# Cross attention's inputs fetched during the recurrence, and the recurrence without its products of zeros

**Trace summary.** One profiled execution on the slowest core, in us unless ns is written; L12 is line 12 of the kernel. 1 busy time (PEld: TensorE's weight loads), 2 busy tenths in 40 slices (PEclk: granted clock), 3 DMA queues, 4 the chain that ended last, 5 costly groups with the idle time before them and its releaser, 6 DMA issues. The chain is left out here.

```text
span 733.8 us, 10810 instructions; the slowest of 8 cores (726.8 to 733.8 us)
## 1 busy us (share of the span) xinstructions
PE 611.7 (83%) x3708; PEld 435.5 (59%) x3708; DVE 404.4 (55%) x1272; ACT 279.3 (38%) x790; POOL 212.4 (29%) x343
## 2 busy tenths in 40 slices
PE   2999998777888878987668979699787896299997
PEld 1777775545646646755455545588545553277775
DVE  3686666578787798679323575311364673332222
ACT  1665564514613723533305566311061662111110
POOL 0133445855676597252010660000101000000000
PEclk9999998698577798578695798799868999599999
DMA  5334441656212212123019700492000000000000
GB/s 119 112 116 148 130 150 45 136 88 145 88 57 87 87 59 87 58 82 119 1 40 138 201 1 2 188 335 80 1 1 1 1 2 9 19 0 1 1 0 15
DMA packets 29072, 54.06 MB, mean 74 GB/s; under 512 B 17973, under 2 KB 19895, under 8 KB 27960
## 3 DMA queue, kind: packets, MB, share of 16 engines
q1 hardware_dynamic: 29018, 53.37, 25.5%
HBM read 50.47 MB, written 1.44 MB: 71 GB/s over the span
## 5 line engine op out<-in xcount | busy, mean ns | idle before, releaser
L534 DVE SCALAR_TENSOR_TENSOR a_acc<-bank,a_scalars,a_acc 128x254 f32<-128x254 f32 (+2 forms) x144 | 59.2, 471 | 30.9 <-ACT a_acc L955 30.6
L1117 PE MATMUL bank<-a_xnT,a_wbuf 128*128 128x256 f32 x320 | 74.1, 388 | 0.0
L1117 PEld LDWEIGHTS bank<-a_xnT,a_wbuf 128*128 128x128 f32 x320 | 61.7, 195 | 9.7 <-issue 1.5
L1153 PEld LDWEIGHTS bank<-a_head,a_beta 128*128 128x128 f32 x256 | 43.6, 250 | 5.3 <-DVE a_head L706 4.0
L2123 DVE TENSOR_TENSOR e_hidden<-e_gated,bank 128x256 f32<-128x256 f32 x28 | 11.8, 421 | 63.3 <-PE bank L2184 63.3
L1153 PE MATMUL bank<-a_head,a_beta 128*128 128x128 f32 (+3 forms) x256 | 42.7, 324 | 1.6 <-DVE a_head L706 1.6
L2139 ACT ACTIVATE e_gated<-bank 128x256 f32<-128x256 f32 x28 | 10.8, 384 | 73.6 <-PE bank L2176 71.4
L769 POOL TENSOR_TENSOR a_head<-a_head,a_beta 128x256 f32<-128x256 f32 x16 | 12.9, 807 | 78.1 <-ACT a_head L973 78.1
L2190 PE MATMUL bank<-g_moe_down,e_hidden 128*128 128x256 f32 x112 | 31.4, 404 | 0.5 <-DVE e_hidden L2123 0.5
L1192 PE MATMUL bank<-a_spread_near,a_xn 64*128 64x128 f32 (+1 forms) x128 | 26.5, 508 | 5.9 <-ACT a_xn L1014 5.0
L2176 PE MATMUL bank<-e_xnT,w_moe_gate 128*128 128x256 f32 x112 | 30.7, 398 | 0.0
(11 more groups left out here) (319 smaller groups left out, 1475.4 us busy)
## 6 DMA issues: line engine op xcount, KB each, us to landing
a_rows<-near_groups SPq DMA_DIRECT2D x30, 512.0 KB, 3.8
a_wbuf<-in_a_w SPq DMA_DIRECT2D x16, 640.0 KB, 5.1
w_moe_gate<-in_e_wg SPq DMA_DIRECT2D x1, 3584.0 KB, 12.7
w_moe_up<-in_e_wu SPq DMA_DIRECT2D x1, 3584.0 KB, 23.1
g_moe_down<-in_e_wd SPq DMA_DIRECT2D x1, 3584.0 KB, 33.1
a_far_dots<-in_m_codes SPq DMA_DIRECT2D x8, 384.0 KB, 5.9
w_moe_gate<-in_m_scales SPq DMA_DIRECT2D x24, 128.0 KB, 9.2
a_dots<-in_a_wo SPq DMA_DIRECT2D x1, 2048.0 KB, 7.5
```

Of the source, the lines that this page charges most:

```text
L534: conv_step.rise(dve.scalar_tensor_tensor(acc[p][:, c, :, late:], bank[:, :, 0:T - late], scalar(h, 4 * c + j), acc[p][:, c, :, late:], AL ...
L1117: ins = pe.matmul(o, w[:, c, i * P:(i + 1) * P], xnT[:, c, :], start=(c == 0), stop=(c == KT - 1))
L1153: return pe.matmul(o, centring, rhs, start=first, stop=last)
```

**Timings so far.**

- time, median of 3: 744.67 us (739.35 to 770.9)
- the profiled execution's own time: 735.7 us
- its span (slowest core), all cores: 733.8 us, 726.8 to 733.8 us
- mean granted TensorE clock of the cores: 0.836 to 0.855
- PE, DVE, ACT, POOL busy: 83%, 55%, 38%, 29%
- recurrence, output projection, cross attention (from the timeline): 143 to 362, 362 to 378, 378 to 458 us

**Task.**

```python
def step(S, xs):
    q_t, k_t, v_t, a_t, b_t = xs
    Sk = jnp.einsum('bhvk,bhk->bhv', S, k_t)
    S = a_t[..., None] * S - (b_t[..., None] * (Sk - v_t))[..., None] * k_t[:, :, None, :]
    o_t = jnp.einsum('bhvk,bhk->bhv', S, q_t)
    return (S, o_t)
...
x = x + _L0_attn_ref(_layernorm(x), ...)
...
q = jnp.einsum('oc,bct->bot', Wq, target) + bq[None, :, None]
k = jnp.einsum('oc,bcs->bos', Wk, source) + bk[None, :, None]
v = jnp.einsum('oc,bcs->bos', Wv, source) + bv[None, :, None]
...
mask = target_mask[:, :, :, None] * source_mask[:, :, None, :]
dot = mask * dot - (1.0 - mask) * NEG
amap = jax.nn.softmax(dot, axis=-1) * mask
...
x = x + _L0_xattn_ref(_layernorm(x), ctx_2048, mask, mask, ...)
x = x + _L0_ffn_ref(_layernorm(x), ...)
x = x + _L1_attn_ref(...)
x = x + _L1_xattn_ref(...)
x = x + _L1_ffn_ref(...)
```

**Modification.** A tile `early_room`, allocated ahead of the recurrence and kept for all later stages, takes the place of `dots`. Its upper parts, once the recurrence has read them for the last time, take the mask and the context, and later the six small tensors of cross attention; its lower part serves as cross attention's `k_spread` and `probsT`. SyncE issues the mask and the context once all far dot products are laid out, and the six tensors once the last far queries are added. The block of cross attention issues none of these any more. `add_zeros` and its 19 calls are gone.

```diff
+EARLY_ROOM = 2 * (T - 32) * B * 16
+class EarlyWeights:
+    NAMES = ("c0_mask_col", "head_rows8", "c0_bias_qk", "c0_w_qk", "c0_wv", "c0_bias_v")
+    def __init__(self, nc, stack, g):
+        s = Section(nc, stack, "early")
+        self.room = s.sb("room", [P, EARLY_ROOM])
+        self.loaded = s.sem("loaded")
+        self.all = 16 * (len(self.NAMES) + 2)
...
+    def load_context(self, sp):
+        sp.dma_start(self.mask, self.dram["c0_mask"].partition_broadcast(P)).then_inc(self.loaded, 16)
+        sp.dma_start(self.ctx, self.dram["ctx_2048"].rearrange("b t d -> t b d")).then_inc(self.loaded, 16)
+    def load_tensors(self, sp):
+        for name, tensor in self.tensors.items():
+            sp.dma_start(tensor, self.dram[name]).then_inc(self.loaded, 16)
...
 def layer0_attention(nc, g, early):
-        dots = s.sb("dots", [P, LANES, 2, FAR])
+        dots = early.room[:, :].rearrange("p (l c j) -> p l c j", l=LANES, c=2)
...
+                wait_far_laid(sp)
+                early.load_context(sp)
                 far_psum.wait(sp, BLOCKS - 1)
                 far_out.wait(sp, 2 * (BLOCKS - 1))
                 reduced.wait(sp, reduced_before(PER_BLOCK * (BLOCKS - 1) + 6))
                 wo_loaded.rise(sp.dma_start(wo, g.dram["a0_wo"]))
+                far_added.wait(sp, PER_BLOCK * (BLOCKS - 1))
+                early.load_tensors(sp)
...
                     if level == 2:
                         weigh(n, 2, 0, True, False)
-                    if x in (1, 5, 6) and n // PER_BLOCK != 2:
-                        add_zeros(n, N)
                     turned_out.wait(pe, turn_index(n))
                     weighed.rise(weigh(n, level, NEWEST, level == 1, True))
-                def add_zeros(n, tokens):
-                    o = p_o[n // PER_CHUNK % 2][:, 0:tokens * LANES]
-                    pe.matmul(o, g_ident, bcast(between[0][:, 0, 0, LANES:2 * LANES], 1, tokens), start=False, stop=False)
...
-                    if (x in (4, 5, 6) and k != 2) or n == 1:
-                        add_zeros(n, 2 * N)
                     sum_queries(n)
...
 def layer0_cross(nc, g, w, retired):
-        k_spread = s.sb("k_spread", [P, B, PER_BLOCK, S])
+        k_spread = w.room[:, 0:B * PER_BLOCK * S].rearrange("p (n k s) -> p n k s", n=B, k=PER_BLOCK)
-        probsT = s.sb("probsT", [P, 2, UNIT_HEADS, 2, T])
+        probsT = w.room[:, B * PER_BLOCK * S:][:, 0:4 * UNIT_HEADS * T].rearrange("p (u h c t) -> p u h c t", u=2, h=UNIT_HEADS, c=2)
...
                 sp.sem_clear(retired)
-                w.load_cross0(sp)
                 sp.wait_ge(w.cross0_loaded, w.cross0_all)
```

More of the change, by code:

```diff
@@ L133, in bcast, with __init__ @@
     return ap.unsqueeze(axis).broadcast_to(shape[:axis] + [count] + shape[axis:])
+class EarlyWeights:
+    NAMES = ("c0_mask_col", "head_rows8", "c0_bias_qk", "c0_w_qk", "c0_wv", "c0_bias_v")
+    def __init__(self, nc, stack, g):
+        s = Section(nc, stack, "early")
+        self.dram = g.dram
+        self.room = s.sb("room", [P, EARLY_ROOM])
+        self.loaded = s.sem("loaded")
+        self.all = 16 * (len(self.NAMES) + 2)
+        end = EARLY_ROOM
+        self.mask, self.ctx = (self.room[:, end - i * B * D:end - (i - 1) * B * D].rearrange("p (b d) -> p b d", b=B) for i in (1, 2))
+        end -= 2 * B * D
+        self.tensors = {}
+        for name in self.NAMES:
+            shape = list(g.dram[name].shape)
+            size = int(np.prod(shape[1:]))
+            view = self.room[0:shape[0], end - size:end]
+            self.tensors[name] = view if len(shape) == 2 else view.rearrange("p (a b) -> p a b", a=shape[1])
+            end -= size
+        self.lowest = end
+    def load_context(self, sp):
[4 more added lines that the diff above has]
+            sp.dma_start(tensor, self.dram[name]).then_inc(self.loaded, 16)
 class Weights:
-    def __init__(self, nc, stack, g):
+    def __init__(self, nc, stack, g, early):
         s = self.section = Section(nc, stack, "w")
@@ L149, in tensors @@
             return {name: s.sb(name, list(d[name].shape)) for name in names}
-        self.cross0 = tensors(("c0_mask_col", "head_rows8", "c0_bias_qk", "c0_w_qk", "c0_wv", "c0_bias_v"))
-        self.cross0_mask = s.sb("c0_mask", [P, B, D])
-        self.ctx = s.sb("ctx", [P, B, D])
+        self.cross0, self.cross0_mask, self.ctx = early.tensors, early.mask, early.ctx
+        self.cross0_loaded, self.cross0_all, self.room = early.loaded, early.all, early.room[:, 0:early.lowest]
         self.attn1 = tensors(("a1_wq", "a1_wk", "a1_wv", "a1_wo", "a1_bias_qk", "a1_bias_vo", "cos_sin", "head_rows16"))
@@ L156, in __init__ @@
         self.pad_int = s.sb("pad_int", [P, B, T], I32)
-        self.cross0_loaded, self.scales_loaded = s.sem("cross0_loaded"), s.sem("scales_loaded")
+        self.scales_loaded = s.sem("scales_loaded")
         self.attn1_loaded, self.cross1_loaded, self.moe_loaded = (s.sem(f"{k}_loaded") for k in ("attn1", "cross1", "moe"))
@@ L164, in load @@
             sp.dma_start(tensor[:], self.dram[name]).then_inc(loaded, 16)
[L166 to L170, removed]
     def load_layer1(self, sp):
@@ L183, in load_moe, with layer0_attention @@
         self.moe_all = 16 * 4
-def layer0_attention(nc, g):
+def layer0_attention(nc, g, early):
     H, HD = 16, P
@@ L2284, in _ @@
                 dve.wait_ge(constants_set, 3)
-        retired = layer0_attention(nc, g)
+        early = EarlyWeights(nc, st, g)
+        retired = layer0_attention(nc, g, early)
         with ExitStack() as late:
-            w = Weights(nc, late, g)
+            w = Weights(nc, late, g, early)
             with ExitStack() as mid:
```

**Forecast.** The prediction took the recurrence as bound by its chain over VectorE, ScalarE and TensorE, and cross attention's start by DMAs alone. Terms 6 + 1 + 2 = 9 us off 744.67 us gave 735.7 us, range 726 to 744 us.

**Outcome.** Change in run time: -0.62%.

The changed kernel takes 737.16 us (median of 20 runs, 734.63 to 760.0), the kernel before 742.38 us (20 runs, 738.2 to 801.24). The ratio is 0.9938, 95% interval 0.9922 to 0.9954: 0.6% or 4.6 us faster, where 9 us were forecast. These mean spans don't resolve less than about 2 us.

What follows compares the result with a forecast made beforehand.

Steps and rivals of the forecast that it cites:

- The fetch lets the context's products start 6 us earlier: At cross attention's start, context and weights fetched early let the first products start near 378.7, not 384.70: 6 us.
- The clock survives the shorter pause, worth 1 us: Cross attention's first products take under 7.5 us if the output projection's clock survives: up to 2 us more, counted as 1.
- All on the path: In cross attention, the whole 6 us shortens the time, as the keys' spreading waited 7.22 us for the last context product.
- The zeros: 2 us saved: In the recurrence, nine of nineteen products of zeros delay a product the next group's solve needs: 3.5 us, counted as 2.
- bound of 0.39 us for each of nine: In the recurrence, each of nine products of zeros delays the product behind it by at most 0.39 us, 3.5 in all.
- Little loss of clock without the zeros: In the recurrence, 270 to 280 us without zeros was granted 0.99, 160 to 170 with them 1.00: little loss expected.
- The DMAs under the recurrence cost nothing: DMAs moved under the recurrence's last groups meet a nearly free queue, and their data is needed 30 us later.

**Why the prediction was right in sign and twice too large.**

The forecast was 9 us, made of 6 us for the early fetch, 1 us for a clock that survives, and 2 us for the products of zeros, and the time 735.7 us. Measured were 4.6 us (ratio 0.9938, interval 0.9922 to 0.9954) and 737.16 us. That the time came so near is in part luck: the 9 us were taken off a median of three runs, 744.67 us, which lay 2.3 us above the median of twenty, 742.38 us. The stated range, 726 to 744 us, would also have held no gain at all.

- *The fetch lets the context's products start 6 us earlier.* Right: they start 6.3 us earlier, 0.75 us after the recurrence's last addition and not 7.09 us, mean of the eight cores.
- *The clock survives the shorter pause, worth 1 us.* The mechanism is right, the size was put three times too low. The products from the first of the context to the one that the keys wait for take 4.37 us at a granted clock of 1.00 where they took 7.70 us at 0.50 (core 3), so 3.3 us. With both terms the keys' spreading comes 5.1 us after the recurrence's last addition and not 14.8 us: 9.7 us were there to be had.
- *"All on the path."* This step failed, and it is the main cause of the missing half. Some 43 us into the stage VectorE multiplies 16 reciprocals by a mask, 0.28 us of work, twice. While GpSimd works through its twelve products of 2.0 us that scale the MLP weights, that operation can be kept out: its longest instance took 7.6 to 12.0 us in the changed kernel and 2.05 to 5.4 us before. In the changed kernel it was held to the end of GpSimd's row on all eight cores; before, that was so on core 3 alone, and on the other seven it got in at the next end of a product. On core 3 VectorE came 8.2 us earlier in the stage, but GpSimd waits for the scales' DMAs, and its row ended only 5.3 us earlier, 51.6 and not 57.0 us after the recurrence's last addition. From the keys' spreading to the last addition the stage grew from 71.9 to 77.8 us, and of 9.7 us 3.8 were left. With that operation on ScalarE, and nothing else changed, the stretch took 64.2 to 68.1 us and the mean span of a core fell from 730.7 to 717.7 us. With GpSimd told to pause after its eighth product until the operation was done, the kernel was 1.8% faster than before (0.9817, interval 0.9759 to 0.9874) and not 0.6%. Written as a product of two tensors on VectorE the operation was held for as long, and the kernel stayed at 0.9932.
- More than the wait itself is lost. TensorE idles for 8.03 us behind it and works at a clock of 0.62 for the next 15.6 us, where with the pause in GpSimd's row the clock stayed at 1.00; between core 3 of the one and core 2 of the other this makes 3.4 us.
- The trace before had a row that pointed to this: a 128x128 VectorE operation of 5.63 us for two, beside GpSimd products, and TensorE idle for 4.98 us behind it. The page of costliest groups does not list it. The prediction read only the stage's start. The Trainium skill, page "SBUF — State Buffer" (Who interferes with whom), states that VectorE and GpSimd share a pair of ports under an exclusive lock; that `tensor_scalar` can enter a mode that takes this pair; and that a VectorE instruction with two inputs in SBUF contends with a GpSimd instruction that reads SBUF. Both forms were held here, 8.28 us and 7.96 us, and ScalarE was not.
- *The zeros: 2 us saved.* Not borne out. Taken out of the kernel before, they made the mean span 734.8 us and not 733.0; put back into the changed kernel, 731.3 us and not 730.7. The recurrence took 238.9 us on the mean of the cores with them and 238.9 us without them (standard errors 0.6 and 0.3 us). The prediction's bound of 0.39 us for each of nine was a bound on TensorE's time; that the recurrence's chain runs over VectorE and ScalarE as well may be why none of it shows, which no run here tests.
- *Little loss of clock without the zeros.* Wrong about the clock: the granted clock of the first block (143 to 184 us) fell to 0.62 on every core in each kernel without them, from 0.79 to 0.83 on most cores and 0.67 to 0.71 on a few, so the argument from one window of another block did not hold. Right about the time: TensorE was busy some 32 us of the 41 in both, and the recurrence took as long.
- *The DMAs under the recurrence cost nothing.* Nothing is seen against it: with the zeros and the early DMAs the recurrence took 239.2 us, with the zeros and without these DMAs 237.8 and 239.3 us in two kernels, while the cores of one execution differ by 7 to 8 us among themselves.

**What to carry to other kernels.**

A gain at the start of a stage is only kept if nothing further on waits for something that did not move with it. Here VectorE, sped up by the early fetch, met a row of GpSimd products that hangs on other DMAs and moved less. Before such a change is counted in full, look down the stage for instances of an operation that last many times their own median, and for what ends at the same moment on the other engine. Where VectorE and GpSimd were the pair, two small changes removed most of the wait here: the small operation on ScalarE (mean span 717.7 and not 730.7 us), or a gap in GpSimd's row (721.3 us).

**What was not expected of the hardware.**

An unbroken row of GpSimd products held one VectorE operation over several ends of single products: 8.28 us over the last four products of 2.0 us (core 3 after), 12.0 us on core 5, and with the pause in the row one end was still passed over on six of eight cores (3.28 us on core 4). In the kernel before, seven of eight cores let it in at the next end of a product (0.94 and 2.06 us on core 0). The Trainium skill, page "SBUF — State Buffer" (Who interferes with whom), says that whichever of the two issues first holds the pair for the whole instruction; by that VectorE should get in at the next end, as on those seven cores, and the changed kernel's rows show that it did not. Why it was passed over stays open. It was held to the row's end on all 24 cores of the three traces that have the early fetch and this operation on VectorE beside an unbroken row, and on one of 16 in the two traces without the early fetch. With the fetch VectorE comes earlier in the row, and the mask that it multiplies by lies in another tile; no run separates the two. The number of products still ahead does not decide it: in the kernel before, cores 3 and 5 both came with three ends ahead, and core 3 was held over them and core 5 was not. VectorE's operations with an input in PSUM ran at their usual 0.42 us beside the same row.
